# An attention block on one core: all batches written out, and the turned tile copied and subtracted over two banks at once

## The edit

- The loop over batches 1 to 14 becomes code written out for each batch; counts that semaphores are compared with are then constants.
- ScalarE copies both banks of `turned` in one operation, and VectorE subtracts over both in one. `turned_ready` and `pT_hi` go up once for each tile, not twice.
- On SyncE a swap of q or k that falls in the same step as the spread of the row sums is issued ahead of it.
- The normalisation's affine step moves from step 26 to step 30.
- A wait of TensorE for the constants, which had already been met, is left out of the step.

```diff
@@ -44,7 +44,7 @@
 XN_HI_STEPS = [42, 44, 45, 46, 48, 50, 51, 52]
 X_STEPS = [0, 0, 0, 0, 4, 6, 8, 10, 12, 14, 16, 18, 43, 45, 46, 47]
 X_BUFS = 4
-AFFINE_STEP = 26
+AFFINE_STEP = 30
 
 
 QKV = [("q", 0), ("k", 0), ("q", 1), ("k", 1), ("v", 0), ("v", 1)]
@@ -250,14 +250,19 @@
             pair, n0 = half // 2, half % 2 * HALF
             return att_spare[:, i, pair, :] if half in (1, 3) else att[:, i, pair, n0:n0 + HALF]
 
+
+        turned_tile = turned[:, :, :].rearrange("p b (s q) -> p b s q", q=HD)
+
+        def pT_place(t, i):
+            q0 = t % 8 // 2 * P
+            return pT[:, t // 8 % 2, i, :, t % 2, q0:q0 + P].rearrange("p s (b q) -> p b s q", q=HD)
+
         block = ctx.enter_context(nc.Block())
 
-        def in_loop(engine, batch):
-
-            batch(0, True, False)
-            with engine.Fori(1, B - 1) as b:
-                batch(b, False, False)
-            batch(B - 1, False, True)
+        def in_order(batch):
+
+            for b in range(B):
+                batch(b, b == 0, b == B - 1)
 
 
         @block.tensor
@@ -353,8 +358,7 @@
                         rows = slice(bank * HD, (bank + 1) * HD)
                         last = nc.tensor.transpose(turned[:, bank, s * HD:(s + 1) * HD],
                                                    probs[rows, t % 2, s * P:(s + 1) * P], ident[rows, rows])
-                        if s == ST - 1:
-                            last.then_inc(turned_ready, 1)
+                last.then_inc(turned_ready, 1)
 
             def turn_rows():
 
@@ -373,8 +377,6 @@
 
 
                     if begun(count := TB * b + t):
-
-                        pe.wait_ge(const_ready, 1)
                         pe.wait_ge(pT_lo, count)
                     turn_tile(t)
                     for i, chunk in dense_of(first, final):
@@ -488,15 +490,13 @@
                                      bias=neg_max[:, t % 4:t % 4 + 1],
                                      accum_out=row_sum[:, t // 8 % 2, t % 8:t % 8 + 1]).then_inc(probs_ready, 1)
 
-            def turned_hi(b, t, bank):
-                act.wait_ge(turned_ready, 2 * TB * b + 2 * t + bank + 1)
-                if t % 8 == 0 and bank == 0:
+            def turned_hi(b, t):
+                act.wait_ge(turned_ready, TB * b + t + 1)
+                if t % 8 == 0:
 
                     if begun(count := HB * b + t // 8 - 1):
                         act.wait_ge(att_done, count)
-                q0 = t % 8 // 2 * P + bank * HD
-                nc.scalar.activation(pT[:, t // 8 % 2, 0, :, t % 2, q0:q0 + HD],
-                                     turned[:, bank, :].rearrange("p (s q) -> p s q", q=HD), ACT.Copy).then_inc(pT_hi, 1)
+                nc.scalar.activation(pT_place(t, 0), turned_tile, ACT.Copy).then_inc(pT_hi, 1)
 
             def keep_rows(b, half):
 
@@ -507,8 +507,7 @@
                 for t in range(TB):
                     if t % 8 == 4 and not (first and t < 8):
                         keep_rows(b, t // 8 - 1)
-                    for bank in range(2):
-                        turned_hi(b, t, bank)
+                    turned_hi(b, t)
                     if not (final and t + 2 >= TB):
                         exp_tile(b, t + 2)
                     for i, chunk in dense_of(first, final):
@@ -603,15 +602,9 @@
                 nc.vector.tensor_reduce(neg_max[:, t % 4:t % 4 + 1], scores[:, t % 2, :], AX.X, ALU.max,
                                         negate=True).then_inc(max_ready, 1)
 
-            def turned_lo(b, t, bank):
-                dve.wait_ge(pT_hi, 2 * TB * b + 2 * t + bank + 1)
-                q0 = t % 8 // 2 * P + bank * HD
-                part = [pT[:, t // 8 % 2, i, :, t % 2, q0:q0 + HD] for i in range(2)]
-                split = nc.vector.tensor_tensor(part[1], turned[:, bank, :].rearrange("p (s q) -> p s q", q=HD), part[0],
-                                                ALU.subtract)
-                if bank == 1:
-
-                    split.then_inc(pT_lo, 1)
+            def turned_lo(b, t):
+                dve.wait_ge(pT_hi, TB * b + t + 1)
+                nc.vector.tensor_tensor(pT_place(t, 1), turned_tile, pT_place(t, 0), ALU.subtract).then_inc(pT_lo, 1)
 
             def scale_att(b, half):
 
@@ -689,8 +682,7 @@
                         max_tile(b, t + 2)
                     if aggregate:
                         gn_aggregate(c)
-                    for bank in range(2):
-                        turned_lo(b, t, bank)
+                    turned_lo(b, t)
                     if t % 8 in (0, 2) and not (first and t < 16):
                         at_batch, half = (b, t // 8 - 2) if t >= 16 else (b - 1, HB - 2 + t // 8)
                         if t % 8 == 0:
@@ -916,12 +908,14 @@
 
             def batch(b, first, final):
                 for t in range(TB):
+                    for i, chunk in dense_of(first, final):
+                        at, kind, pair, part = chunk
+                        if kind in "qk" and part == 1 and split_step(chunk) + 1 == t:
+                            (swap_q if kind == "q" else swap_k)(b, pair)
                     if t % 8 == 4 and not (first and t < 8):
                         spread_rows(b, t // 8 - 1)
                     for i, chunk in dense_of(first, final):
                         at, kind, pair, part = chunk
-                        if kind in "qk" and part == 1 and split_step(chunk) + 1 == t:
-                            (swap_q if kind == "q" else swap_k)(b, pair)
                         if at + 1 == t and kind == "p":
                             store(b, part)
                         if at - 1 == t and kind == "p":
...
-            in_loop(pe, batch)
+            in_order(batch)
...
```

More of the change, by code:

```diff
@@ L549, in _ @@
             exp_tile(0, 1)
-            in_loop(act, batch)
+            in_order(batch)
             keep_rows(B - 1, HB - 1)
@@ L751, in _ @@
             max_tile(0, 1)
-            in_loop(dve, batch)
+            in_order(batch)
             scale_att(B - 1, HB - 2)
@@ L838, in _ @@
                 qkv_split_lo(-1, chunk)
-            in_loop(pool, batch)
+            in_order(batch)
             att_split_lo(B - 1, HB - 2)
@@ L947, in _ @@
             sp.dma_start(w_proj_in, proj_wT.rearrange("(c p) o -> p c o", p=P)).then_inc(w_proj_loaded, 16)
-            in_loop(sp, batch)
+            in_order(batch)
             spread_rows(B - 1, HB - 1)
```

## The computation

```python
xg = xf.reshape(b, NUM_GROUPS, c // NUM_GROUPS, s)
xn = ((xg - mean) * rsqrt(var + EPS)).reshape(b, c, s) * norm_g + norm_b
qkv = jnp.einsum('oc,bcs->bos', qkv_w, xn) + qkv_b
q, k, v = jnp.split(qkv, 3, axis=1)          # each to (b, 8, 64, s)
w = softmax(jnp.einsum('bhct,bhcs->bhts', q * scale, k * scale))
a = jnp.einsum('bhts,bhcs->bhct', w, v).reshape(b, c, s)
return x + (jnp.einsum('oc,bcs->bos', proj_w, a) + proj_b)
```

## Baseline

| What | Value |
|---|---|
| Median of 3 runs | 3659.23 us (3659.04 to 3661.16) |
| Profiled execution, its own time | 3660.54 us |
| Its span in the trace | 3658.6 us |
| PE busy | 3522.5 us, 96% |
| DVE busy | 2996.6 us, 82% |
| ACT busy | 2668.5 us, 73% |
| POOL busy | 929.8 us, 25% |
| Granted TensorE clock, mean | 0.993 |
| Twelve matmuls of one dense chunk, as at 1936.43 us | 2.76 us |

### Profiler output for the unedited kernel

The page is one execution under the profiler, slowest core; times in us unless marked ns, Lnnn a source line. Parts: engine busy times, 40 slices in busy tenths (PEclk is TensorE's granted clock), DMA queues, the critical chain, the costliest instruction groups (busy, mean ns, idle before and its releaser), DMA issues.

```text
span 3658.6 us, 104078 instructions
## 1 busy us (share of the span) xinstructions
PE 3522.5 (96%) x39616; PEld 1969.1 (54%) x39616; DVE 2996.6 (82%) x4423; ACT 2668.5 (73%) x4873; POOL 929.8 (25%) x794
## 2 busy tenths in 40 slices
PE   6999999999999999999999999999999999999998
PEld 3555555555555555555555555555555555555554
DVE  7888888788887888878878888888878888888785
ACT  5777777777677776777767777777777777777775
POOL 3122322323222232222312223222232322223222
PEclk9999999999999999999999999999999999999999
DMA  3122221221212212122221212212122221222112
GB/s 107 37 56 66 70 77 39 68 76 59 85 31 72 73 59 86 38 73 65 65 83 46 76 51 75 73 55 73 48 80 65 62 84 36 73 73 63 51 31 84
DMA packets 186010, 236.43 MB, mean 65 GB/s; under 512 B 18560, under 2 KB 112768, under 8 KB 185472
## 3 DMA queue, kind: packets, MB, share of 16 engines
q1 hardware_dynamic: 185472, 229.20, 21.3%
HBM read 136.33 MB, written 34.08 MB: 47 GB/s over the span
## 4 chain that ended last, share of the span: by engine, by line
PE 84%; DVE 4%; DMA 3%; issue 3%; ACT 2%; SPq 2%; POOL 0%; DVEq 0%; ACTq 0%; POOLq 0%
PE dense L268 35%; PE scores L332 19%; PE att_acc L342 16%; PE turned L354 14%; DMA k_swap<-k_nat 2%; DVE pT L610 1%; DMA recip_dram<-recip_turned 1%; SPq L914 1%; ACT probs L487 1%; DVE neg_max L603 1%; SPq L877 1%; ACT pT L498 1%; PE dense L361 0%; DVE mean_scaled L597 0%; PE scores L268 0%
## 5 line engine op out<-in xcount | busy, mean ns | idle before, releaser
L603 DVE TENSOR_REDUCE neg_max<-scores 128x1 f32<-128x1024 f32 x1024 | 1251.6, 1222 | 565.0 <-PE scores L332 562.9
L498 ACT ACTIVATE pT<-turned 128x512 f16<-128x512 f32 x2048 | 1111.4, 595 | 583.0 <-PE turned L354 578.0
L610 DVE TENSOR_TENSOR pT<-turned,pT 128x512 f16<-128x512 f32 x2048 | 1308.6, 680 | 18.1 <-ACT pT L498 9.7
L487 ACT ACTIVATE probs<-scores,neg_max 128x1024 f32<-128x1024 f32 x1024 | 1144.3, 1117 | 30.9 <-DVE neg_max L603 28.4
L332 PE MATMUL scores<-k_nat,q_nat 64*128 64x512 f16 x3072 | 840.1, 380 | 58.2 <-DMA k_swap<-k_nat 29.4
L332 PE MATMUL scores<-k_swap,q_swap 64*128 64x512 f16 x3072 | 840.6, 381 | 0.0
L354 PEld LDWEIGHTS turned<-ident,probs 64*128 64x128 f32 x16384 | 658.1, 139 | 326.5 <-issue 218.0
L342 PE MATMUL att_acc<-pT,v_sb 128*64 128x512 f16 x6144 | 764.9, 384 | 0.0
L354 PE MATMUL turned<-ident,probs 64*128 64x64 f32 x16384 | 695.7, 224 | 47.6 <-DVE pT L610 45.1
L268 PE MATMUL dense<-xn,w_qkv 128*128 128x512 f16 x3048 | 717.0, 386 | 3.3 <-ACT recip_turned L504 3.0
L268 PEld LDWEIGHTS dense<-xn,w_qkv 128*128 128x128 f16 x3048 | 281.5, 99 | 333.0 <-issue 24.4
(11 more groups left out here) (65 smaller groups left out, 1716.6 us busy)
## 6 DMA issues: line engine op xcount, KB each, us to landing
x_in<-x SPq DMA_DIRECT2D x240, 256.0 KB, 3.1
q_swap<-q_nat SPq DMA_DIRECT2D x128, 256.0 KB, 3.4
recip_rows<-recip_dram SPq DMA_DIRECT2D x256, 128.0 KB, 3.0
resid<-x SPq DMA_DIRECT2D x128, 256.0 KB, 3.1
out<-out_sb SPq DMA_DIRECT2D x128, 256.0 KB, 2.4
k_swap<-k_nat SPq DMA_DIRECT2D x128, 128.0 KB, 2.4
att<-att_spare SPq DMA_DIRECT2D x32, 256.0 KB, 3.0
pT<-qkv_wT SPq DMA_DIRECT2D x3, 768.0 KB, 7.3
```

The costliest lines, as they stand in the source:

```text
L487: nc.scalar.activation(probs[:, t % 2, :], scores[:, t % 2, :], ACT.Exp, bias=neg_max[:, t % 4:t % 4 + 1], accum_out=row_sum[:, t // 8 % 2 ...
L498: nc.scalar.activation(pT[:, t // 8 % 2, 0, :, t % 2, q0:q0 + HD], turned[:, bank, :].rearrange("p (s q) -> p s q", q=HD), ACT.Copy).then_ ...
L603: nc.vector.tensor_reduce(neg_max[:, t % 4:t % 4 + 1], scores[:, t % 2, :], AX.X, ALU.max, negate=True).then_inc(max_ready, 1)
L610: split = nc.vector.tensor_tensor(part[1], turned[:, bank, :].rearrange("p (s q) -> p s q", q=HD), part[0], ALU.subtract)
```

## Forecast, written ahead of the run

TensorE, 96% busy, was taken to set the pace, with the copy-subtraction chain setting the turn after odd tiles. About +200 us (or 190) for the merge and about -80 us for the other edits gave 3772 us, range 3710 to 3825.

## Timing with the edit

Run time went up by 0.9%.

The kernel after took 3693.4 us (median of 4 runs, 3690.57 to 3695.08) against 3660.19 us before: a ratio of 1.009 with a 95% interval of 1.0072 to 1.0107.

What follows compares the result with a forecast made beforehand.

Steps and rivals of the forecast that it cites:

- the merge: Copy and subtraction over both banks: 0.4 us more on each of 512 odd tiles, about +200 us, or 190.
- the other edits: Loop edges, k swap and later affine step: gains set against the longer chain, which brought the sum to about -80 us.
- the swap with the affine step: On SyncE, the earlier k swap takes back most of 29.4 us; the later affine step perhaps 8 of 45.1 us.
- the overlap, not the engines' busy time, decides: Between ScalarE's copy and VectorE's subtraction: merged, the subtraction waits for the whole copy, about 1.1 us, instead of starting after 0.65.
- the chain: Copy, subtraction, then TensorE's next turn, through the one `turned` buffer: about 1.9 us before, 2.3 us after.
- TensorE has no slack behind an odd tile: After an odd tile only attend and a score tile fill TensorE's time, so the chain already sets the next turn's start.
- The 0.15 us seen between subtraction and turn: After an odd tile, the next turn starts 0.15 us after the subtraction ends, read as the chain setting the start.
- Loop written out: At the loop's edges: 27.3 us of waits disappear, and perhaps 20 us of slower dense chunks over 13 edges.
- slow dense chunks behind the edges: Dense chunk behind a loop edge takes 4.45 us against 2.76; part of this goes, 13 times, perhaps 20 us.

## Looking back

### Why the direction was right and the size was wrong

**The main cause.** The kernel got slower because one copy and one subtraction over both banks no longer overlap: the subtraction of bank 0 used to run under the copy of bank 1. With copy and subtraction per bank put back and all else as after, the kernel took 3544.83 us, so the merge costs 149 us. The other edits gain 112 us over the 3656.98 us of before, and the difference, 37 us, is the 33 us measured, within the spread of the sessions. The merge alone on the kernel before took 3814.62 us, 158 us more.

**Which steps failed.** The forecast was +190 to +200 us for the merge and -80 us for the other edits. The merge measured +149 us and the other edits -112 us, both on the faster side of the forecast, so the errors added up: +113 us were forecast, +33 measured. The merge was priced at 0.4 us on every one of 512 odd tiles; it costs 0.35 us at some half of them and less at the others. The wait for the constants, worth 31 us, stood in the sum at nothing, and the swap with the affine step was taken for 33 us and gave 51. The direction came of the right mechanism, but the 33 us left between the two terms are of the size of the errors in them (41 to 51 us and 32 us), so the sign held by a small margin.

**That the overlap, not the engines' busy time, decides** was right. VectorE and ScalarE both became less busy, by 30 and 55 us, and the kernel slower. With the copy split again and only the subtraction merged it took 3724.45 us: the subtraction started 1.12 us after the first copy, as against 0.65 us where both are per bank.

**The merge was over-sized: about 200 us forecast, 149 measured.** The forecast had the chain grow by 0.4 us, from 1.9 to 2.3 us. Its length after came out right, 2.34 us from copy to turn, as two errors met: the copy took 1.02 us and not 1.1, and the hand-overs to VectorE and TensorE were left out. The one to TensorE was left out of the length before as well, which is 1.99 us with copy and subtraction per bank and all else as after. That makes 0.35 us for an odd tile.

**That TensorE has no slack behind an odd tile** was right for most of them only. After an odd tile TensorE has attend (1.42 us) and a score tile (0.75 us) while it waits for `turned` to come free. In the kernel after, all 32 odd tiles of a batch take 3.03 to 3.05 us from turn to turn. With copy and subtraction per bank and all else as after, 17 of them take 2.68 us and pay the 0.35 us in full. Eight also turn the row sums: there TensorE's own work ended last, they took 2.87 us, and the merge costs them 0.17 us. The other seven took 2.75 to 2.98 us, as the subtraction started late (five) or TensorE also formed the group means (two), and pay 0.06 to 0.3 us. From first turn to first turn a batch took 216.87 us per bank and 225.85 merged, 9.0 us more, or 144 us for 16 batches, near the 149.

The Trainium skill, page "VectorE: DVE Perf Modes", section "The TRN2 errata", says that an operation with its source in SBUF pays a fixed latency for each instruction, so that "a single large tile pays it once". Here the copy reads PSUM, and the subtraction reads one operand from PSUM and one from SBUF. The traces show a saving in that direction, but a small one: 1.02 us for one copy of 1024 columns against 1.08 for two of 512, and 1.22 against 1.28 for the subtraction. The section's formula for a float32 operation of two tensors, (N + 151) / 0.96 ns, gives estimates of 1224 ns at 1024 and 691 ns at 512. The traces' means for the subtraction, which has one float16 operand, are 1224 and 680 ns. The 0.35 us is what the lost overlap costs after these savings of 0.06 us each.

**The gains were under-sized: about 80 us forecast, 112 measured.** By edit:

| Edit | Forecast, us | Measured, us | From |
|---|---|---|---|
| Loop written out | 47 | 30 | 3656.98 to 3627.21, written out alone |
| Swap ahead of the row sums, and affine step at 30 | about 33 (25 and 8) | 51 | 3627.21 to 3576.02, copy and subtraction per bank and the wait for the constants kept |
| Met wait left out | 0 | 31 | 3576.02 to 3544.83, that wait left out too |

The 51 and the 31 us are each between runs of two sessions, and good to some 4 us.

The met wait is the step that was not in the sum at all. A wait of TensorE for the constants, already satisfied, stood ahead of its wait for the subtraction in each step and held the turn back by 0.08 us (1.42 us after the first subtraction's start, against 1.34) at the odd tiles without slack. The 0.15 us seen between subtraction and turn was read as the chain's own, and more than half of it was this: without that wait it is 0.06 us.

The swap and the affine step depend on each other. With the swap alone put back behind the row sums the kernel took 3592.16 us, 47 us more than the 3544.83 us without it, and TensorE waited 41.3 us for the swap, not the 29.4 us that the trace of before lists and the forecast took as the most to be had. In the kernel before, the affine step at 26 kept TensorE waiting for a subtraction two tiles before it asked for the keys: 1.33 us in each of 15 batches, 20 us, where the forecast had 8. With the step at 30 that wait goes, TensorE asks for the keys earlier, and a swap behind the row sums makes it wait there instead. So the 51 us belong to both edits; no run has the swap ahead with the affine step at 26, and how they share the 51 us is open.

For the loop, the forecast had 27 us of waits and some 20 us for slow dense chunks behind the edges (4.45 us against 2.76 in the one that it had read). The traces show 27 us and 12 us: the chunk was slow behind eight of the 13 edges only. About 6 of these 39 us come back at other steps, which the runs do not take apart.

### What to carry to other kernels

Where one engine's result is the next one's input inside a loop with a single buffer, two half operations can beat one whole: look at what the second engine does while the first works, and at whether that chain sets the start of the next step, before counting saved overheads. Read a wait list as the waits of that kernel only: they grow when the work around them shrinks, and a wait that is always met costs an instruction, which is paid where the chain has no slack. A change made of several edits is best run edit by edit: here a loss of 149 us hid a gain of 112 us.

### What was not expected of the hardware

- A semaphore wait of TensorE that is already met, in front of another wait, delayed the turn by 0.08 us (1.42 against 1.34 us behind the first subtraction's start) and cost 31 us over 1021 more instructions. Where TensorE had other work to the end, as at the eight tiles of a batch that also turn the row sums, it cost nothing.
- A loop's edge cost TensorE 27.3 us in 13 idle stretches, up to 2.4 us each, and behind one of 1.88 us, from 1.2 us after TensorE had resumed, the granted clock was 0.62 over 4.5 us. The dense chunk was slow behind eight of the 13. The levels are 1.2 and 2.4 GHz, so this is a mean over both.
- The copy and subtraction over two banks of PSUM ran no slower for each column than over one: 1023 ns at 1024 columns against 595 at 512, and 1224 against 680.
